# Odd heads' half passes find their own minima, and the first gate and up weights come in eight pieces

## The edit

The second half pass no longer reads the first one's minimum and no longer waits for it; the bias instruction of an odd head takes the lower of the two minima. The gate and up weights are loaded in eight pieces of 256 KB: one behind head 6 of tile 0, then one behind head 10 of each of tiles 0 to 6. The SP queue's loop over tiles 2 to 6 is written out.

```diff
+W_PIECES = (16 * DK, 16 * DK, 16)
...
+            def load_piece(n):
+
+                m, c = n // DK, n % DK
+                sp.dma_start(w_raw[m][:, c, :], w_rows[m][0, :, c, :]).then_inc(w_in[m], 16)
...
-                    if first and h in (9, 11):
+                    if h == 10 and i < QT - 1 or first and h == 6:
                         sp.wait_ge(v_rounded, DK)
-                        load_weights(0, 0, [(h - 9) // 2])
+                        load_piece(i + 1 if h == 10 else 0)
...
-            with sp.Fori(2, QT - 1) as i:
+            for i in range(2, QT - 1):
                 transpose_tile(i, False, True)
...
-                act.wait_ge(w_in[m], 16 * k + 16)
+                act.wait_ge(w_in[m], 16 * k + W_PIECES[m])
...
                 dve.wait_ge(scores_full, 2 * H * i + 2 * h + c + 1)
-                if c:
-                    dve.wait_ge(scores_taken, 2 * H * i + 2 * h + 1)
                 at, lowest = SCORE_BANKS[h % 4][c], (s_low if c else s_first)[:, h % 4:h % 4 + 1]
                 nc.vector.tensor_scalar(
                     staged[h % 4][:, 1024 * c:1024 * c + 1024], psum[:, at:at + 2, :].rearrange("p b k -> p (b k)"),
-                    q_step_now[:, h:h + 1], s_first[:, h % 4:h % 4 + 1] if c else None, ALU.mult, ALU.min,
+                    q_step_now[:, h:h + 1], None, ALU.mult, ALU.min,
                     accum_out=lowest).then_inc(scores_taken, 1)
...
-                nc.vector.tensor_scalar(exp_bias[:, h % 4:h % 4 + 1], s_low[:, h % 4:h % 4 + 1], LN255, None, ALU.add).then_inc(bias_made, 1)
+                at = slice(h % 4, h % 4 + 1)
+                if h % 2:
+                    nc.vector.tensor_scalar(exp_bias[:, at], s_low[:, at], s_first[:, at], LN255, ALU.min, ALU.add).then_inc(bias_made, 1)
+                else:
+                    nc.vector.tensor_scalar(exp_bias[:, at], s_low[:, at], LN255, None, ALU.add).then_inc(bias_made, 1)
```

## The program it belongs to

```python
attn = jnp.einsum('bhqd,bhkd->bhqk', q, k)               # q, k quantised to int8 steps
attn = jax.nn.softmax(attn.astype(jnp.float32), axis=-1)
attn = _fq_unsigned(attn, axis=-1)                       # round(attn / (rowmax / 255)) * (rowmax / 255)
out = jnp.einsum('bhqk,bhkd->bhqd', attn, v)
...
gate = jnp.einsum('btd,edf->betf', x, Wg)
up = jnp.einsum('btd,edf->betf', x, Wu)
h = jax.nn.silu(gate) * up
```

## The kernel as it stood

| what | value |
|---|---|
| time, median of 3 (lowest to highest) | 770.43 us (768.18 to 771.6) |
| the profiled execution, time / span | 766.53 us / 764.7 us |
| busy over the span | PE 635.9 (83%), DVE 583.2 (76%), ACT 448.1 (59%), POOL 379.9 (50%) |
| first half passes, L1174 | 64 of 1265 ns, no idle time before them |
| second half passes, L1174 | 64 of 1344 ns, 7.7 us idle before all of them |
| whole passes, L1163 | 64 of 2346 ns, 1.0 us idle before all of them |
| exponentials, L873 | 128 of 1996 ns, 53.4 us idle before all, 50.9 of it released by DVE's `exp_bias` |
| attention | from about 141 to 468 us of the span |
| transposes, L430 | issued by SP; in 264 to 345 us they landed 3.1 / 3.7 / 4.6 us (least, median, most) after their issue |

### Profiler output for the unedited kernel

The page is one execution under the profiler, slowest core; times in us unless marked ns, Lnnn a source line. Parts: engine busy times, 40 slices in busy tenths (PEclk is TensorE's granted clock), DMA queues, the critical chain, the costliest instruction groups (busy, mean ns, idle before and its releaser), DMA issues.

```text
span 764.7 us, 16282 instructions
## 1 busy us (share of the span) xinstructions
PE 635.9 (83%) x5281; PEld 330.3 (43%) x5281; DVE 583.2 (76%) x999; ACT 448.1 (59%) x532; POOL 379.9 (50%) x409
## 2 busy tenths in 40 slices
PE   6999999565776767677767688789999999999993
PEld 2434433232333434343434346355555555555551
DVE  4777698999999999999999999877537456465330
ACT  5244147587888888888888887425434344344321
POOL 4364455433557676767676764024453354344503
PEclk9999999899899999998999999799999999999997
DMA  8868857799998989898999998337787977967704
GB/s 231 231 141 182 180 127 142 130 154 240 175 161 154 201 164 202 170 193 167 196 172 189 177 186 150 105 122 210 221 231 179 237 176 190 243 157 220 144 12 54
DMA packets 330559, 132.26 MB, mean 173 GB/s; under 512 B 305044, under 2 KB 305044, under 8 KB 330520
## 3 DMA queue, kind: packets, MB, share of 16 engines
q1 hardware_dynamic: 323344, 115.53, 69.5%
q0 software_dynamic: 7168, 16.26, 10.1%
q10 hardware_dynamic: 8, 0.01, 0.0%
HBM read 44.33 MB, written 12.06 MB: 74 GB/s over the span
## 4 chain that ended last, share of the span: by engine, by line
PE 42%; issue 25%; DVE 15%; DMA 7%; ACT 3%; SPq 3%; POOL 2%; DVEq 1%; ACTq 0%; POOLq 0%
PE psum L1427 32%; PE psum L1543 6%; DVE spare L1174 4%; DMA work<-work 2%; DMA keys_region<-values_region 2%; PE psum L1600 2%; SPq L331 2%; DVE spare L1163 2%; ACT work L873 2%; DMA resid<-in_x_dram 2%; PE psum L1505 1%; DMA work<-in_ctx_dram 1%; PE psum L1683 1%; DVE work L1102 1%; DVE q_amax L1097 1%
## 5 line engine op out<-in xcount | busy, mean ns | idle before, releaser
L873 ACT ACTIVATE work<-spare,exp_bias 128x2048 int16<-128x2048 f32 (+1 forms) x128 | 255.4, 1996 | 53.4 <-DVE exp_bias L1181 50.9
L601 POOL CAST work<-work 128x2048 int16<-128x2048 uint8 x63 | 118.8, 1891 | 85.1 <-DMA work<-work 75.8
L1163 DVE TENSOR_SCALAR_CACHE_REDUCE spare<-psum,q_step_now 128x2048 f32<-128x2048 f32 x64 | 150.2, 2346 | 1.0 <-PE psum L1543 1.0
L1543 PE MATMUL psum<-keys_region,work 128*128 128x512 f16 x256 | 78.6, 414 | 53.1 <-DVE spare L1174 29.6
L702 POOL DMA_INDIRECT work<-x_rows,slot_tok x32 | 51.3, 1602 | 107.0 <-DVE slot_w L1359 73.4
L1543 PE MATMUL psum<-keys_region,bias_hl 128*128 128x512 f16 x256 | 74.0, 393 | 36.5 <-DVE spare L1174 31.3
L1174 DVE TENSOR_SCALAR_CACHE_REDUCE spare<-psum,q_step_now,s_first 128x1024 f32<-128x1024 f32 x64 | 86.0, 1344 | 7.7 <-PE psum L1543 3.8
L714 POOL DMA_INDIRECT out_dram<-keys_region,slot_tok x32 | 51.7, 1616 | 73.5 <-ACT keys_region L947 66.2
L1174 DVE TENSOR_SCALAR_CACHE_REDUCE spare<-psum,q_step_now 128x1024 f32<-128x1024 f32 x64 | 81.0, 1265 | 0.0
L1427 PE MATMUL psum<-work,spare 128*128 128x480 f16 (+1 forms) x396 | 79.2, 360 | 1.9 <-DVE work L1336 1.9
L1505 PEld LDWEIGHTS psum<-values_region,work 128*128 128x128 f16 x2048 | 68.9, 96 | 26.9 <-DMA work<-work 10.4
(11 more groups left out here) (218 smaller groups left out, 1026.6 us busy)
## 6 DMA issues: line engine op xcount, KB each, us to landing
spare<-in_L_ffn_Wg_dram SPq DMA_DIRECT2D x8, 1024.0 KB, 5.8
spare<-in_L_ffn_Wu_dram SPq DMA_DIRECT2D x8, 1024.0 KB, 10.7
spare<-in_L_ffn_Wd_dram SPq DMA_DIRECT2D x8, 1024.0 KB, 15.4
work<-in_ctx_dram SPq DMA_DIRECT2D x3, 1024.0 KB, 6.1
work<-work SPq DMA_TRANSPOSE x185, 3.5
resid<-in_x_dram SPq DMA_DIRECT2D x2, 1024.0 KB, 9.0
x_rows<-work SPq DMA_DIRECT2D x8, 256.0 KB, 2.1
out_dram<-work SPq DMA_DIRECT2D x8, 256.0 KB, 2.4
```

Of the source, the lines that this page charges most:

```text
L601: nc.gpsimd.tensor_copy(p_T_int[h % 4 // 2], pair_bytes[h % 4 // 2]).then_inc(unpacked, 1)
L873: nc.scalar.activation(last_int[h % 2] if words and h >= H - 2 else p_int[h % 4], scores, ACT.Exp, bias=exp_bias[:, h % 4:h % 4 + 1], scal ...
L1163: nc.vector.tensor_scalar(staged[h % 4], psum[:, at:at + 4, :].rearrange("p b k -> p (b k)"), q_step_now[:, h:h + 1], None, ALU.mult, ALU.min,
L1543: ins = nc.tensor.matmul(bank(at + piece), q_now[h // HQ][:, h % HQ, :], key_parts[:, h // 2, 1024 * c + 512 * piece:1024 * c + 512 * piec ...
```

## On the chip

Change in run time: -0.46%.

The changed kernel takes 766.63 us (763.96 to 768.47, 13 runs) against 770.32 us (768.18 to 773.15, 13 runs) for the kernel before, a ratio of 0.9954 with a 95% interval of 0.9937 to 0.9971. It is faster by 3.7 us, about a third of what was forecast.

The account below looks back on a forecast made before the run. The prediction took attention to be bound by DVE and summed -11.5 us (half passes), -2 us (weight loads) and +3 us (later transposes) to about -10.5 us, so 760 us, 8 in 10 between 753 and 768.

Parts of the forecast that it names:

- DVE bounds attention, and what leaves its sequence leaves the time: Steady attention tile: DVE, busy 39.97 of 40.50 us, sets the time, so 0.18 us a pair saves 11.5 us over 64 pairs.
- The wait for the first half's minimum: Second half pass of each pair of heads: it starts 0.14 us late for this wait, and that goes.
- The second scalar: Second half pass: 1.34 against 1.27 us, so 0.07 us a pair goes; the odd head's bias takes back 0.03 us.
- The 1 MB loads in tile 0: Two late loads push transposes back, costing DVE 2.7 us in the stretch behind; loading in pieces wins 2 us.
- 3 us taken back for later transposes that hold PE: Attention tiles: with DMA share about 1, later transposes sometimes hold PE and so DVE, costing 3 us.
- The pair with two projections: One pair per tile where PE is also tight; part of the reason for taking back 3 us.
- The strongest way to the other side: Full DMA stalls each of seven tiles with a piece for 2.09 us: 14.6 us, so 774 us; chance of slower 0.06.

## Afterwards

### Why the prediction was wrong

The main cause of the small gain: POOL's serial chain from the unpacking of head 14 to that of head 2 in the next tile lasts 15.3 us whatever the pace of the pairs. It had 0.15 us of room before. With faster pairs and late starts it holds PE at heads 8 and 9, and through PE the bounding DVE: stalls of 11.3 us at heads 8 to 11 of tiles 2 to 7, against 1.4 us before. As an estimate from the stalls with and without it, about 2 of the 11.3 us (and 1.1 of the 1.4 us) are PE running at half its granted clock, to which it fell behind the wait in two of the six tiles. With two Newton rounds (8 small instructions) taken out of that chain, the changed kernel took 755.74 us, where the kernel before took 768.81 us beside it, and those stalls were zero; the same edit on the kernel before gave 769.15 us against 769.99 us, nothing that can be measured.

- *DVE bounds attention, and what leaves its sequence leaves the time.* Right for an undisturbed pair and wrong for the tile. DVE bounded a steady tile, busy for 39.97 of 40.50 us, but a second bound lay 0.15 us behind the first. Busy shares, 28.39 us for POOL and 28.86 us for PE, can't show this; the distance from POOL's end to PE's start at heads 8 and 9 does.
- *The wait for the first half's minimum, 0.14 us a pair.* Right in size: the start of the second half pass came from 0.21 to 0.07 us after the bias in front of it. The wait and the scalar that reads the minimum left together, and no run parts them. The odd head's bias, which gained a second scalar but no fresh wait, starts 2.27 us after the start of the whole pass in front of it in both kernels, which speaks for the wait. The Trainium skill (VectorE: DVE Perf Modes, The DRAIN you can't avoid) says of a chain of copies that "the semaphore costs nothing extra here". This trace has another case, a pass behind a wait for the minimum that an earlier pass writes out, with a short instruction between them, and it started 0.14 us later.
- *The second scalar, 0.07 us, and 0.03 us back for the bias.* Right in kind: the pass went from 1.34 to 1.28 us, the odd bias from 0.15 to 0.21 us, of which 0.05 us comes through. Together an undisturbed pair gained 0.16 us, not 0.18: 10.1 us over the passes of attention instead of 11.5.
- *The 1 MB loads in tile 0, 2 us.* Right: 2.8 us of stall at the start of tile 1 went in the trace. With only the half passes changed and the loads left at 1 MB each, 5.0 us stood there. Both stalls began with PE waiting for a transpose (2.67 and 2.97 us) and went on at half of PE's clock.
- *3 us taken back for later transposes that hold PE, with the DMA near its limit and PE tight.* This is the step that failed, in size and in what held: PE waited for POOL, whose chain the sum had no term for. The stalls grew by 9.9 us at heads 8 to 11 and by 1.2 us elsewhere, 11.1 us in all; in the traces the sum is -10.1 - 2.8 + 11.1 = -1.9 us (with rounding), and the medians, over more runs, have -3.7 us. The DMA had its part in it, but as a delay and not as a limit: the 256 KB piece behind head 10 puts the landing of head 12 back and with it the start of the chain, from 5.8 to about 7.3 us of the tile. With only the half passes changed the stalls at these heads were 6.3 us, with only the pieces (and the queue's loop written out) 4.4 us, with both 11.3 us. So at the new pace the pieces gave back there (11.3 - 6.3 = 5.0 us) what they won at tile 1 (5.0 us): the kernel with only the half passes changed took 767.49 us, ratio 0.9971, no measurable distance from the 0.9954 of the whole. Without the 3 us the sum was -13.5 us; the changed kernel with the shorter chain took 13.1 us less than the kernel before, so this term is where the forecast went wrong.
- *The pair with two projections.* It was named as tight, but little time went there: 1.2 of the 11.3 us fall in it (heads 10 and 11), 10.0 us in the pair before it.
- *The strongest way to the other side, a stall of 2.09 us in each of seven tiles.* The size was nearly right, by luck: six tiles of 1.9 us on average. The cause was another, the wait for POOL and not a full DMA.

The Trainium skill (Trainium Architecture — The Big Picture, Inside one NeuronCore) says that each engine has its own instruction stream and that they meet only through semaphores. This trace agrees: PE stood for 2.09 us on head 2's unpacking although POOL had, in front of it in its own stream, the normalising of the rows of two tiles back, which head 2's products don't use.

How far the single stalls go varies: with only the half passes changed they were 0.3 to 0.7 us in four of the six tiles and 2.0 us or more in the other two. In those two the chain started at 6.8 and 6.9 us of the tile, where it was 6.0 to 6.2 us in the others, and PE's clock fell to half behind the wait, which added about 1 us each. What makes some tiles start the chain late with no piece in the queue was not tried and stays open.

### What to carry to other kernels

Before making the bounding engine faster, look for waits that are just not there: find, in a steady tile, each place where another engine's result arrives within a few tenths of a us of its use, and subtract the new pace times the pairs in between. A serial chain on an engine that is 70% busy bounds a tile as well as a full engine does, and small dependent instructions add up in it: here 14 at 0.37 us from start to start, each for 128x1 work, are 5.2 of 15.3 us, in front of something urgent. A wait can also cost more than its length: here PE's clock fell behind some of them. A load that is spread out to be gentle still delays whatever stands behind it in the same queue; put it where the thing behind it has room.

### What the runs showed of the hardware

- A pass of DVE that waits for the written-out minimum of the pass before, and reads it as a scalar, started 0.14 us later than one that doesn't, with a short instruction in between in both cases (0.21 against 0.07 us after it).
- With a second per-partition scalar an instruction took 0.06 us more, on a pass over 1024 columns (1.34 against 1.28 us) and on one of a single column (0.21 against 0.15 us) alike. The one of a single column also has one operation more, so that the scalar has a fixed cost, whatever the length, is suggested and not shown.
- A 256 KB load issued between two transposes in the queue, with the DMA share at 0.94 (0.93 without it), put the next tile's chain back by 1.4 us.
- PE's granted clock fell to half behind an idle time of 2.09 us, and a stall of DVE in which it fell was about 1.0 us longer than the wait for POOL explains (2.3 and 2.8 us behind waits of 1.53 and 2.09 us). It didn't fall behind a wait of 1.92 us in tile 7.
